# Half of the DRAM copies of the FFN weights moved from the attention into the output projection

## The edit

Of the 32 copies `BWC[n] <- BW[n]`, only the first 16 are still issued with the other copies. Copies 16 to 23 are issued after the load of the first residual tile, each once `w_mm` has reached 1, 4, ..., 22: one in each of the passes 0 to 7. Copies 24 to 31 come after the fourth store of `X1D`, gated by `w_mm` at 25, 28, ..., 46. What is copied, where to, and what waits for it stay as they were.

```diff
@@ -452,8 +452,11 @@
         g.dma_start(out=t.AGC[k], in_=t.AG[k]).then_inc(t.agc_st, 16)
     for oc in range(8):
         g.dma_start(out=t.BMC[oc], in_=t.BM[oc]).then_inc(t.bmc_st, 16)
-    for n in range(32):
+    def copy_bw(n):
         g.dma_start(out=t.BWC[n], in_=t.BW[n]).then_inc(t.bwc_st[n // 4], 16)
+
+    for n in range(16):
+        copy_bw(n)
 
 
     g.wait_ge(t.xoc_st, 128)
@@ -479,10 +482,16 @@
                         in_=t.OSTA[hf][:]).then_inc(t.outa_st[hf], 16)
 
     residual(0)
+    for n in range(16, 24):
+        g.wait_ge(t.w_mm, 3 * (n - 16) + 1)
+        copy_bw(n)
     for tile in range(4):
         residual(tile + 1)
         g.wait_ge(t.x1_rdy, tile + 1)
         g.dma_start(out=t.X1D[tile], in_=t.Y[tile][:]).then_inc(t.x1_st[tile], 16)
+    for n in range(24, 32):
+        g.wait_ge(t.w_mm, 3 * (n - 16) + 1)
+        copy_bw(n)
     for tile in range(5, 8):
         residual(tile)
     reload(0)
```

## The program it belongs to

```python
q = (hidden_states @ Wq.T).reshape(b, s, H, D).transpose(0, 2, 1, 3)
kc = (hidden_states @ Wk_down.T) ...
k = (k_cmp @ Wk_up.T) ...
...
attn = jax.nn.softmax(scores, axis=-1)
out = jnp.einsum('bhqk,bhkd->bhqd', attn, v)
return out @ Wo.T
...
base = xf @ base_W.T
logits = xf @ gate_W.T
top_vals, top_idx = jax.lax.top_k(logits, TOP_K)
...
out = base + lora_out
...
x = x + _layernorm(_L0_attn_ref(_layernorm(x), Wq, ..., Wo))
x = x + _layernorm(_L0_ffn_ref(_layernorm(x), base_W, gate_W, lora_A, lora_B))
```

## Baseline

| | before |
|---|---|
| median of 3 runs | 2392.69 us |
| profiled execution, its own time | 2401.62 us |
| its span on the slowest core (core 7) | 2400.6 us |
| spans of the eight cores | 2390.2 to 2400.6 us |
| mean granted TensorE clock | 0.99 |
| PE busy | 2300.4 us (96%) |
| VectorE busy | 928.5 us (39%) |
| ScalarE busy | 755.4 us (31%) |
| GpSimd's DMA queue, share of 16 engines' span | 58.6% |
| SyncE's DMA queue, share of 16 engines' span | 18.8% |

### Its profile

The page is one execution under the profiler, slowest core; times in us unless marked ns, Lnnn a source line. Parts: engine busy times, 40 slices in busy tenths (PEclk is TensorE's granted clock), DMA queues, the critical chain, the costliest instruction groups (busy, mean ns, idle before and its releaser), DMA issues.

```text
span 2400.6 us, 35950 instructions; the slowest of 8 cores (2390.2 to 2400.6 us)
## 1 busy us (share of the span) xinstructions
PE 2300.4 (96%) x13194; PEld 1106.4 (46%) x13194; DVE 928.5 (39%) x1716; ACT 755.4 (31%) x861; POOL 110.1 (5%) x220
## 2 busy tenths in 40 slices
PE   7899999999998999999999987999999999999997
PEld 3344444444444454555554433444445444544443
DVE  0675453412324566666666630003411341113004
ACT  4100000000006888888888830003110311012003
POOL 2000000000060000000000000000000000000000
PEclk9999999999999999999999998999999999999999
DMA  9589999939999999999999996445644453449444
GB/s 149 97 142 163 154 156 152 162 60 165 177 155 109 110 108 110 111 108 110 110 109 124 130 128 188 147 157 189 233 148 158 175 211 136 150 154 319 165 149 197
DMA packets 48999, 358.77 MB, mean 149 GB/s; under 512 B 8833, under 2 KB 8833, under 8 KB 15234
## 3 DMA queue, kind: packets, MB, share of 16 engines
q0 software_dynamic: 22672, 202.36, 58.6%
q1 hardware_dynamic: 26162, 154.12, 18.8%
HBM read 512.63 MB, written 100.66 MB: 255 GB/s over the span
## 4 chain that ended last, share of the span: by engine, by line
PE 86%; DMA 6%; DVE 2%; issue 2%; DVEq 1%; ACT 1%; POOL 0%; POOLq 0%; ACTq 0%; SPq 0%
PE ps L880 33%; PE ps L552 15%; PE ps L739 10%; PE ps L789 9%; PE ps L683 7%; PE ps L768 3%; PE ps L633 2%; DMA XT<-XTO 2%; DMA WQ<-WQ 2%; DMA W<-WOC 2%; PE ps L670 1%; PE ps L835 1%; DMA XRA<-XOC 1%; PE ps L750 1%; DVEq L1152 1%
## 5 line engine op out<-in xcount | busy, mean ns | idle before, releaser
L880 PE MATMUL ps<-W,Q 128*128 128x512 bf16 x4096 | 893.0, 380 | 20.3 <-DMA W<-WOC 18.7
L880 PEld LDWEIGHTS ps<-W,Q 128*128 128x128 bf16 x4096 | 400.6, 98 | 504.2 <-issue 26.3
L1403 ACT ACTIVATE P<-ps 128x1024 bf16<-128x1024 f32 (+1 forms) x576 | 512.2, 960 | 78.5 <-PE ps L739 75.5
L552 PE MATMUL ps<-XT,WQ 128*128 128x512 bf16 x1920 | 418.2, 380 | 8.5 <-DMA WQ<-WQ 5.8
L739 PE MATMUL ps<-Q,KF 128*128 128x512 bf16 (+15 forms) x1536 | 322.8, 315 | 17.1 <-issue 12.8
L789 PE MATMUL ps<-P,VF 128*128 128x512 bf16 (+15 forms) x1536 | 322.2, 314 | 8.8 <-DVE OSB L1136 3.3
L552 PEld LDWEIGHTS ps<-XT,WQ 128*128 128x128 bf16 x1920 | 187.0, 98 | 236.7 <-issue 15.2
L1147 DVE RECIPROCAL RZ<-ps 128x256 f32<-128x256 f32 x128 | 219.9, 1739 | 68.2 <-PE ps L801 68.2
L789 PEld LDWEIGHTS ps<-P,VF 128*128 128x128 bf16 x1536 | 132.2, 98 | 120.7 <-issue 34.1
L739 PEld LDWEIGHTS ps<-Q,KF 128*128 128x128 bf16 x1536 | 125.3, 98 | 135.4 <-issue 56.9
L683 PE MATMUL ps<-XR,WKV 128*128 128x512 bf16 x768 | 166.6, 379 | 0.0
(11 more groups left out here) (134 smaller groups left out, 1311.1 us busy)
## 6 DMA issues: line engine op xcount, KB each, us to landing
W<-WOC SPq DMA_DIRECT2D x64, 1024.0 KB, 5.6
W<-BWC SPq DMA_DIRECT2D x64, 1024.0 KB, 4.8
WOC<-WO POOLq DMA_DIRECT2D x32, 1024.0 KB, 167.8
BWC<-BW POOLq DMA_DIRECT2D x32, 1024.0 KB, 574.0
WQ<-WQ POOLq DMA_DIRECT2D x30, 1024.0 KB, 14.1
XS<-XB POOLq DMA_DIRECT2D x24, 1024.0 KB, 19.8
XR<-XTB POOLq DMA_DIRECT2D x24, 1024.0 KB, 14.1
XT<-XTO POOLq DMA_DIRECT2D x16, 512.0 KB, 33.8
```

The costliest lines, as they stand in the source:

```text
L552: return pe.matmul(bank(t, b0 + e), t.WQ[hd % 3][:, c * 128:(c + 1) * 128], t.XT[:, c * 1024 + e * 512:c * 1024 + (e + 1) * 512], start=(c ...
L880: return pe.matmul(bank(t, p % 2 * 4 + tt), t.Q[:, q:q + 128], t.W[FIRST[p, c // 8] % 4][:, (c % 8) * 512:(c % 8 + 1) * 512], start=(c == ...
L1403: s.activation(t.P[n % NPR][:, 0:wid], t.PS[j % NSLOT][:, 0:wid], AF.Exp, scale=SCALE).then_inc(t.exp_rdy, 1)
```

## Measured

New time over old: 0.9973, so close to no change.

The changed kernel takes 2388.36 us (median of 10 runs, 2383.87 to 2390.99), the kernel before 2394.05 us in the same comparison. The ratio is 0.9973, with a 95% interval of 0.9965 to 0.9982: faster by 5.7 us. In some executions, of whichever kernel, four of the cores were granted a lower clock and took longer; the medians, ratios and means over several executions given here are without these.

A forecast was written before the change was run, and what follows sets the result against it. It took PE's single wait for weight pieces in the output projection as the bound: 18.7 us of wait plus 1.3 us of restart make 20 us, 18 of it counted, giving 2374.5 us (range 2369 to 2384).

The forecast's parts named there:

- What bounds the kernel there: Output projection: PE is held only by its weight pieces, once; a load takes 39.02 us and PE idles 18.7 us.
- What the change removes: Projection's start: the copy backlog ends near 1286 us, so the 18.7 us wait and 1.3 us of slow restart go.
- the sum: Output projection: 18.7 us of wait and 1.3 us of restart, together 20 us on this core, 18 of it taken.
- That the moved copies cost little: Passes with moved copies: one adds about 10 us of DMA in 28 us; a 16 us load fits within 21 us.
- The way to the other side: After the fourth store, about 1690 us: back-to-back copies make loads take 39 us, PE loses 18 us; slower, chance 0.05.
- The slowest core: Projection's start: other cores wait less (8.7 and 12.7 us) and the slowest counts, so 18 of 20 us is taken.

## Afterwards

### Why the prediction was wrong: the moved copies meet in one place

The prediction was 2374.5 us (2369 to 2384), 18 us faster; the kernel took 2388.4 us, 5.7 us faster. The direction was right, the size was not.

**What bounds the kernel there (right).** It said that PE is held in the output projection by nothing but its weight pieces, once: a load issued while the attention's backlog of copies still filled the DMA engines took 39 us, PE had 21 us in hand, and idled 18.7 us. So it is on core 7; on cores 0, 1, 2, 4 and 5 there is a second wait in the same place.

**What the change removes (right).** It said that with 16 copies fewer the backlog ends 120 us before the projection, and that the wait and its slow restart go. They do: after the change the last copy of the backlog lands on core 1 at 1262.5 us, 141 us before the projection's first product, and the loads issued between 1385 and 1450 us land in 4.7 to 7.5 us. (Before, it lands at 1446.0 us there and at 1455.5 us on core 7, for which the prediction had 1441.) Four kernels are free of the wait behind the later copies, which is told of below (at most 2.1 us of it is left): with the moved copies 24 and 25 put back into the attention; with these put back and copies 19 and 20 issued together; with copies 16 to 23 alone moved; and with the moved copies left out. In them the stretch from the projection's first product to the end takes 971.2 to 971.5 us on the mean of the eight cores, and 993.6 before. In the same order they are at ratios of 0.9943, 0.9915, 0.9940 and 0.9926 to the kernel before, 14 to 20 us faster, where the sum had 18.

**That the moved copies cost little (wrong, and this is the main cause of the outcome).** The prediction took one copy in each pass, 10 us of DMA in 28, and a load that lands in 16 us at worst. For the single copies that holds: in passes 0 to 5 of core 1 the loads beside them land in 4.7 to 7.5 us, in passes 0 to 7 of all cores in 16.6 us at worst, and a kernel without any moved copy isn't faster in the stretch (971.5 us) than one with 14 (971.2 us). But copies 24 and 25 stand in GpSimd's program behind the fourth store of X1D, which goes out at 1674 us when both gates have long been passed, and copy 26 follows in the next pass. Three copies and the store fill the engines from 1675 to 1717 us, and in that time a load of a weight piece takes 34.70 us against the 23.5 us that three pieces last there (21 us, and the transposes of that pass). PE waits 11.2 us (11.0 to 13.9 us over seven of the cores, in one or two waits, and 8.8 us on core 5) and then runs 68 products in 17.41 us and not in 14.7 (a pass of 128 takes 27.63 us: 68 x 27.63 / 128), as the granted clock is 0.50 at the restart. That is 13.9 us on core 1, and its stretch is 13.8 us above the 971.2 us of the kernels without the wait. With only copies 24 and 25 put back into the attention the wait is gone; with three copies bunched in another pass, far from the stores, it comes back on six of the cores (31.08 us for a load, 10.6 us of waiting on core 5); with two bunched no core waits more than 2.1 us. How much the stores and residual loads before the bunch, and the third copy 15 us behind the other two, add to the wait wasn't tried.

**The way to the other side.** The prediction named this very bunch, with a load of 39 us and 18 us of waiting, and put it at 0.05 as part of a slower kernel. Each half of it was to be had from rows of before: the trace showed when the fourth store would go out (about 1690 us) and when pass 10 begins, so that two gates would be open by then, and it showed that a load behind a queue of copies takes 39 us. Set against the 18 us gained, the wait of some 12 us and its restart leave 4 us, and not a loss. It was a term of the sum, not a rival to it.

**The slowest core.** The prediction had 20 us on core 7 and took 18 of it for the slowest core, since other cores waited less, 8.7 and 12.7 us. That was a choice of two: of the seven others three waited less, and four longer, 19.1 to 33.0 us. These are the waits of core 5, which begins the projection at 1388.5 us, and of core 3, which begins it at 1408.5 us, in the kernel before (us in total, times, longest us):

```profile
PE ps L880 <- DMA W<-WOC: 33.0, 2, 17.9
...
PE ps L880 <- DMA W<-WOC: 8.7, 1, 8.7
```

Each core waits for the end of its own backlog of copies, and these end close together, at 1441.8 to 1457.5 us, while the projection begins at 1388.5 to 1410.6 us. So a core that comes late tends to wait less, and the wait partly evens out the spread of the attention's end. Over all executions the fastest core is 13 to 14 us ahead of the slowest in the kernel before, 18 us with the change, and 18 to 25 us in the four kernels without the new wait. In these four the mean of the eight spans falls by 16.7 to 20.8 us against the kernel before, and the time, by its ratio, by 14 to 20 us. In the two with the most executions (copies 24 and 25 put back, copies 16 to 23 alone moved) it is 17.2 and 16.7 us on the mean and 13.6 and 14.4 us in the time. The 18 us of the prediction lie within what the four gained, but they came from two cores that were not typical, and that is luck. The 22.4 us between the stretches of 993.6 and 971.2 us are more than any of this, probably because the profiled execution before is a long one (its eight spans are 2395.2 us on the mean, those of the others 2386.5 to 2386.6). What makes the attention's end spread wasn't tried.

### What to carry to other kernels

A gate is a lower bound: where a gated transfer stands in program order behind something later than its gate, the transfers collect there and come in one bunch, so write down for each the later of its gate and of what stands before it in its queue's program. Judge background transfers by the longest backlog that they can form against the time that the prefetched buffers last (some 21 us here: with two copies at once PE waited 2.1 us at most, with three up to 10.9 us), not by their mean share. And a wait that ends at much the same time on all cores hides their differences, so a cure can be worth less on the slowest core than on the mean.

### What the runs showed of the hardware

**A load behind a backlog of copies is slow.** In the attention, where only copies run, the engines move 111 GB/s at a share of 1.00 (core 1 after the change: us, PE, PEld, DVE, ACT, POOL busy, PEclk, DMA share, GB/s):

```profile
700.00:1240.00 540.00, 505.85 (x3957) 267.65 (x3956) 319.79 (x677) 427.48 (x481) 9.71 (x20) 0.98 1.00 111
```

While the bunch is in work, from 1690 to 1710 us, they move 142 and 143 GB/s. That leaves about 32 GB/s for the weight loads, an estimate from these rows, where PE uses 1 MB in 6.9 us, some 150 GB/s. Beside a single copy the same loads take up to 7.5 us in passes 0 to 5 of core 1, and 16.6 us at worst in passes 0 to 7 of all cores. The Trainium skill, "DMA: Bandwidth & Descriptors", section "Queues, rings and completion order", says that each DMA engine takes turns between its queues, a packet at a time. The trace fits that for single copies (7.5 us for a load beside one, 4.8 us without) but doesn't show an even division in the backlog: from 1690.5 to 1716.8 us no load landed on core 1, while copies landed every 9 to 10 us. Why wasn't tried.

**How fast a bunch drains seems to depend on the other cores.** With three copies at once in pass 3, six cores issued their bunch at 1477.6 to 1490.6 us (each from its own span's start), and their last copy landed after 30.4 to 36.5 us. Cores 1 and 6 issued theirs at 1473.6 and 1507.8 us, and it was done in 26.4 and 26.0 us. Chain of waits of core 6:

```profile
1469.91 44.26 PE ps L889 x205
...
1514.28 20.63 DMA W<-WOC
```

Its load took 20.63 us, within the 21 us, and the core waited 0.2 us. Core 1 had a load of 22.5 us and waited 2.0 us. The Trainium skill, "HBM Reference", section "Specifications (TRN2)", says that two cores share a memory domain's bandwidth; that would fit, but the spans' starts aren't aligned between cores, and no run here had one core working alone.
